# Copying the sums out behind tile 20, and finishing tiles 21 and 22 by plain scatters

**Profile.** One profiled execution on the slowest core, in us unless ns is written; L12 is line 12 of the kernel. 1 busy time (PEld: TensorE's weight loads), 2 busy tenths in 40 slices (PEclk: granted clock), 3 DMA queues, 4 the chain that ended last, 5 costly groups with the idle time before them and its releaser, 6 DMA issues. The chain is left out here.

```text
span 633.6 us, 10820 instructions
## 1 busy us (share of the span) xinstructions
PE 598.0 (94%) x4008; PEld 514.0 (81%) x4008; DVE 457.9 (72%) x803; ACT 336.0 (53%) x603; POOL 255.7 (40%) x313
## 2 busy tenths in 40 slices
PE   8999999899999999999999858999999999999993
PEld 7889988898889988996667646788888888888882
DVE  4867588767886697769888957776767767677750
ACT  4447522762367334554776652656565655657540
POOL 3317820784058433684454613123132332323312
PEclk9999999999999999999999977999999999999998
DMA  8988887899869647861000346999999999999933
GB/s 286 321 305 234 259 324 207 224 278 315 279 190 281 196 134 183 235 172 43 1 3 1 135 141 233 377 333 336 350 323 360 325 343 339 340 353 335 358 100 83
DMA packets 66035, 152.62 MB, mean 241 GB/s; under 512 B 7504, under 2 KB 47952, under 8 KB 55088
## 3 DMA queue, kind: packets, MB, share of 16 engines
q1 hardware_dynamic: 61568, 145.91, 68.8%
q0 software_dynamic: 4416, 6.03, 5.5%
HBM read 121.52 MB, written 31.46 MB: 241 GB/s over the span
## 5 line engine op out<-in xcount | busy, mean ns | idle before, releaser
L630 ACT ACTIVATE wide_high<-region_a 128x1024 fp32r<-128x1024 f32 (+1 forms) x108 | 105.6, 994 | 101.5 <-PE psum L1599 89.6
L1078 DVE TENSOR_TENSOR wide_low<-region_a,wide_high 128x1024 fp32r<-128x1024 f32 x92 | 112.2, 1221 | 64.0 <-ACT wide_high L630 64.0
L566 POOL TENSOR_TENSOR wide_low<-region_a,wide_high 128x512 fp32r<-128x512 f32 x64 | 82.4, 1290 | 18.4 <-ACT wide_high L630 14.4
L1616 PE MATMUL psum<-region_a,region_w 128*128 128x256 f32 x368 | 83.2, 379 | 0.3 <-ACT region_w L630 0.3
L1379 PE MATMUL psum<-turned_high,wide_low 128*128 128x256 f32 x256 | 79.6, 311 | 2.4 <-DVE turned_low L989 1.5
L1599 PE MATMUL psum<-wide_high,turned_low 128*128 128x512 f32 x184 | 77.9, 424 | 1.5 <-issue 0.8
L1616 PEld LDWEIGHTS psum<-region_a,region_w 128*128 128x128 f32 x368 | 69.6, 190 | 10.7 <-issue 0.5
L1379 PE MATMUL psum<-turned_high,wide_high 128*128 128x256 f32 x256 | 72.4, 283 | 0.0
L1379 PE MATMUL psum<-turned_low,wide_high 128*128 128x256 f32 x256 | 72.2, 282 | 0.0
L1599 PE MATMUL psum<-wide_high,turned_high 128*128 128x512 f32 x184 | 72.1, 392 | 0.0
L1599 PE MATMUL psum<-wide_low,turned_high 128*128 128x512 f32 x184 | 71.9, 391 | 0.0
(11 more groups left out here) (201 smaller groups left out, 1205.4 us busy)
## 6 DMA issues: line engine op xcount, KB each, us to landing
region_a<-turned_up SPq DMA_DIRECT2D x23, 2048.0 KB, 9.9
region_a<-turned_down SPq DMA_DIRECT2D x23, 1024.0 KB, 7.5
region_a<-ctx_dram SPq DMA_DIRECT2D x16, 1024.0 KB, 8.9
turned_up<-region_w SPq DMA_DIRECT2D x64, 256.0 KB, 4.2
region_w<-L_ffn_wg_dram SPq DMA_DIRECT2D x16, 512.0 KB, 6.4
region_w<-L_ffn_wu_dram SPq DMA_DIRECT2D x16, 512.0 KB, 6.1
region_w<-L_ffn_wd_dram SPq DMA_DIRECT2D x16, 512.0 KB, 5.8
turned_down<-region_w SPq DMA_DIRECT2D x32, 256.0 KB, 4.2
```

The costliest lines, as they stand in the source:

```text
L566: nc.gpsimd.tensor_tensor(val_lo[:, g % 4], ctx_sb[n][:, g * PAIR:(g + 1) * PAIR, :], val_hi[:, g % 4].bitcast(F32), ALU.subtract).then_in ...
L630: return nc.scalar.activation(dst, src, ACT.Copy)
L1078: nc.vector.tensor_tensor(w_lo[:, k % RING], group_of(k), w_hi[:, k % RING].bitcast(F32), ALU.subtract).then_inc(low_ready, 1)
L1616: last = nc.tensor.matmul(bank[6][:, 0:D], hidT[n][:, ic * P:(ic + 1) * P], rows, start=ic == 0, stop=ic == IC - 1)
```

**Old kernel.**

| what | value |
|---|---|
| median of 3 runs | 635.89 us (634.18 to 636.04) |
| the profiled execution | 635.36 us |
| its span in the trace | 633.6 us |
| TensorE (PE) busy | 94% of the span |
| VectorE (DVE) busy | 72% |
| ScalarE (ACT) busy | 53% |
| GpSimd (POOL) busy | 40% |
| granted TensorE clock, mean | 0.982 of full speed |

**Task.**

```python
def _moe_forward(x, gate_w, wg, wu, wd):          # 1024 tokens of 256, 8 experts of 1024, top 2
    logits = x_flat @ gate_w.T
    top_v, top_i = jax.lax.top_k(logits, K)
    probs = jax.nn.softmax(top_v.astype(jnp.float32), axis=-1).astype(logits.dtype)
    one_hot = jax.nn.one_hot(top_i, E, dtype=probs.dtype)
    combine = jnp.einsum('tk,tke->et', probs, one_hot)
    def body(acc, ws):
        wge, wue, wde, we = ws
        hidden = jax.nn.silu(x_flat @ wge.T) * (x_flat @ wue.T)
        return (acc + we[:, None] * (hidden @ wde.T), None)
    out, _ = jax.lax.scan(body, jnp.zeros_like(x_flat), (wg, wu, wd, combine))
...
x = x + _moe_forward(layernorm(x), ...)
```

**Patch.** Two tiles are taken out of the series of adding transfers. `sum_dram` is copied to the output when tile 20 has been added. GpSimd gathers the rows of `sum_dram` for the tokens of tiles 21 and 22; VectorE adds tile 21's result to its rows, and both tiles' rows are written into the output by plain indirect transfers, tile 22's after tile 21's. For a token that stands in both, tile 21's result is also added to tile 22's rows, by a product with a 128x128 matrix that is one where the tokens of two slots are equal. TensorE's order at the end becomes: half of tile 21's down product, the turns of tile 22's hidden rows, the other half, half of tile 22's down product (into another bank), the product with the matrix, and the other half.

```diff
@@ -44,6 +44,7 @@
 MATGROUPS = MAT // BANK
 SLOT_TILES = (TOK * TOPK + E * (P - 1)) // P
 SLOTS = SLOT_TILES * P
+ADDED = SLOT_TILES - 2
 SPARE = P
 PICKS = TOPK * TILES
 WARM = 5
@@ -136,6 +137,8 @@
         hid = [x3nT_f[:, n * INNER:(n + 1) * INNER] for n in range(2)]
         *xg, hidT0, hidT1, yt0, yt1, silu0, silu1 = cut(region_w, [D] * AHEAD + [INNER] * 2 + [D] * 2 + [INNER] * 2)
         hidT, yt, silu = [hidT0, hidT1], [yt0, yt1], [silu0, silu1]
+        _, last_tokens, same = cut(region_w, [4 * MAT - 2 * P, P, P])
+        before_last = sb("tokens_before_last", 1)
 
         xr_t = sb("residual", TILES * D)
         xr = xr_t[:, :].rearrange("p (t d) -> p t d", t=TILES)
@@ -279,7 +282,12 @@
         y_stored = [sem(f"y_stored{n}") for n in range(2)]
         sums_begun = sem("sums_begun")
         paused = sem("paused")
-        out_stored = sem("out_stored")
+        out_copied, rows_out = sem("out_copied"), sem("rows_out")
+        rows_back = [sem(f"rows_back{n}") for n in range(2)]
+        tokens_wide, tokens_turned, same_found = sem("tokens_wide"), sem("tokens_turned"), sem("same_found")
+        shared_done, shared_added, rows_added = sem("shared_done"), sem("shared_added"), sem("rows_added")
+        out_rows = out.rearrange("b n d -> (b n) d")
+        back = [xg[0], xg[AHEAD - 1]]
 
 
         rooms = [pv_done, scores_done, probs_turned, *w_stored, probsT_ready, scores_out, x1_ready]
@@ -376,7 +384,8 @@
             for i in range(2, len(small)):
                 load_weight(i, small_loaded)
             sp.wait_ge(first_consts, 1)
-            sp.dma_start(x3_dram[TOK:TOK + SPARE, :], zeros[0:SPARE, 0:D]).then_inc(zero_stored, 16)
+            for rows in (x3_dram, sum_dram):
+                sp.dma_start(rows[TOK:TOK + SPARE, :], zeros[0:SPARE, 0:D]).then_inc(zero_stored, 16)
             for k in range(2):
                 for h in range(2):
                     load_half(k, h)
@@ -440,10 +449,11 @@
 
 
             for n in range(2):
-                sp.wait_ge(y_stored[n], 16 * ((SLOT_TILES + 1 - n) // 2))
+                sp.wait_ge(y_stored[n], 16 * ((ADDED + 1 - n) // 2))
             sp.dma_start(out.rearrange("b (q r) d -> (b q) (r d)", q=P // BATCH),
-                         sum_dram[0:TOK, :].rearrange("(q r) d -> q (r d)", q=P)).then_inc(out_stored, 16)
-            sp.wait_ge(out_stored, 16)
+                         sum_dram[0:TOK, :].rearrange("(q r) d -> q (r d)", q=P)).then_inc(out_copied, 16)
+            sp.wait_ge(out_copied, 16)
+            sp.wait_ge(rows_out, 16 * (SLOT_TILES - ADDED))
 
 
         @block.gpsimd
@@ -608,14 +618,33 @@
                     in_=yt[n], in_offset=None, compute_op=ALU.add).then_inc(y_stored[n], 16)
 
             pool.wait_ge(rows_stored, 16 * DUOS)
-            pool.wait_ge(zero_stored, 16)
+            pool.wait_ge(zero_stored, 32)
             pool.wait_ge(tokens_ready, 1)
             for j in range(AHEAD):
                 gather_rows(j)
             for j in range(SLOT_TILES):
                 if 0 < j and j - 1 + AHEAD < SLOT_TILES:
                     gather_rows(j - 1 + AHEAD)
-                store_results(j)
+                if j < ADDED:
+                    store_results(j)
+            pool.wait_ge(xgT_ready, SLOT_TILES)
+            pool.wait_ge(y_stored[(ADDED - 1) % 2], 16 * ((ADDED + 1) // 2))
+            for n in range(SLOT_TILES - ADDED):
+                pool.indirect_dma_start(
+                    out=back[n], out_offset=None,
+                    in_=sum_dram, in_offset=bass.IndirectOffsetOnAxis(ap=token[:, ADDED + n:ADDED + n + 1], axis=0)).then_inc(rows_back[n], 16)
+
+            def scatter_out(j, rows):
+                pool.indirect_dma_start(
+                    out=out_rows, out_offset=bass.IndirectOffsetOnAxis(ap=token[:, j:j + 1], axis=0),
+                    in_=rows, in_offset=None, bounds_check=TOK - 1, oob_is_err=False).then_inc(rows_out, 16)
+
+            pool.wait_ge(out_copied, 16)
+            pool.wait_ge(rows_added, 1)
+            scatter_out(ADDED, back[0])
+            pool.wait_ge(rows_out, 16)
+            pool.wait_ge(y_ready, SLOT_TILES)
+            scatter_out(ADDED + 1, yt[(ADDED + 1) % 2])
 
 
         @block.scalar
@@ -1185,7 +1214,12 @@
                     dve.wait_ge(tokens_ready, 2)
                 if j > 1:
                     dve.wait_ge(y_stored[n], 16 * (j // 2))
-                nc.vector.tensor_scalar(yt[n], bank[6][:, 0:D], weight[:, j:j + 1], None, ALU.mult).then_inc(y_ready, 1)
+                if j < SLOT_TILES - 1:
+                    nc.vector.tensor_scalar(yt[n], bank[6][:, 0:D], weight[:, j:j + 1], None, ALU.mult).then_inc(y_ready, 1)
+                else:
+                    dve.wait_ge(shared_added, 1)
+                    nc.vector.scalar_tensor_tensor(out=yt[n], in0=bank[0][:, 0:D], scalar=weight[:, j:j + 1], in1=back[1],
+                                                   op0=ALU.mult, op1=ALU.add).then_inc(y_ready, 1)
 
             tile_xgT(0, 0)
             dve.wait_ge(weights_found, 1)
@@ -1203,8 +1237,21 @@
                 tile_hid(j, n, 1).then_inc(hid_ready, 1)
                 if j + 1 < SLOT_TILES:
                     low(4 * j + 6)
+                if j == 2:
+                    nc.vector.tensor_copy(before_last[:, :], token[:, ADDED:ADDED + 1])
+                    nc.vector.tensor_copy(last_tokens, token[:, ADDED + 1:ADDED + 2].broadcast_to([P, P])).then_inc(tokens_wide, 1)
+                if j == SLOT_TILES - 1:
+                    dve.wait_ge(tokens_turned, 1)
+                    nc.vector.tensor_scalar(same, bank[7][:, 0:P], before_last[:, :], None, ALU.is_equal).then_inc(same_found, 1)
                 if j > 0:
                     tile_y(j - 1, 1 - n)
+
+            dve.wait_ge(y_ready, ADDED + 1)
+            dve.wait_ge(rows_back[0], 16)
+            nc.vector.tensor_tensor(back[0], yt[ADDED % 2], back[0], ALU.add).then_inc(rows_added, 1)
+            dve.wait_ge(rows_back[1], 16)
+            dve.wait_ge(shared_done, 1)
+            nc.vector.tensor_tensor(back[1], back[1], bank[7][:, 0:D], ALU.add).then_inc(shared_added, 1)
             tile_y(SLOT_TILES - 1, 0)
 
 
@@ -1605,17 +1652,18 @@
                         if j + 1 < SLOT_TILES:
                             tile_turn(j + 1)
 
-            def tile_down(j, n):
+            def tile_down(j, n, part=range(IC), to=bank[6]):
                 pe.wait_ge(down_loaded[n], 16 * (j // 2 + 1))
-                if j > 0:
+                if 0 < j < SLOT_TILES - 1:
                     pe.wait_ge(y_ready, j)
-                for ic in range(IC):
+                for ic in part:
                     if ic % TPG == 0:
                         pe.wait_ge(hidT_ready, j * 2 + ic // TPG + 1)
                     rows = w_down[n].rearrange("p (a k q c r) -> p q k c a r", a=QUADS, k=KPI, q=QUADS, c=DC)[:, ic // KPI, ic % KPI]
-                    last = nc.tensor.matmul(bank[6][:, 0:D], hidT[n][:, ic * P:(ic + 1) * P], rows,
+                    last = nc.tensor.matmul(to[:, 0:D], hidT[n][:, ic * P:(ic + 1) * P], rows,
                                             start=ic == 0, stop=ic == IC - 1)
-                last.then_inc(y_done, 1)
+                    if ic == IC - 1:
+                        last.then_inc(y_done, 1)
 
 
             keep_warm(WARM_ROUTED[1])
@@ -1625,10 +1673,20 @@
             for j in range(SLOT_TILES):
                 n = j % 2
                 tile_up(j, n)
-                if j > 0:
+                if 0 < j < SLOT_TILES - 1:
                     tile_down(j - 1, 1 - n)
+            pe.wait_ge(xgT_ready, SLOT_TILES)
+            pe.wait_ge(tokens_wide, 1)
+            turn(bank[7][:, 0:P], last_tokens).then_inc(tokens_turned, 1)
+            tile_down(SLOT_TILES - 2, 1, range(TPG))
             turn_hid(SLOT_TILES - 1, 0)
-            tile_down(SLOT_TILES - 1, 0)
+            tile_down(SLOT_TILES - 2, 1, range(TPG, IC))
+            pe.wait_ge(silu_ready, 2 * SLOT_TILES)
+            tile_down(SLOT_TILES - 1, 0, range(TPG), bank[0])
+            pe.wait_ge(same_found, 1)
+            pe.wait_ge(y_ready, ADDED + 1)
+            nc.tensor.matmul(bank[7][:, 0:D], same, yt[ADDED % 2], start=True, stop=True).then_inc(shared_done, 1)
+            tile_down(SLOT_TILES - 1, 0, range(TPG, IC), bank[0])
 
 
 _INS = ["x", "ctx_1024", "L0_xattn_w1_w", "L0_xattn_w1_b", "L0_xattn_w2_w", "L0_xattn_w2_b", "L0_attn_q_w", "L0_attn_q_b",
```

**Forecast.** The last tile's chain was taken to set the end: with the 5.9 us copy moved off it and two plain scatters in series, the end moves from 633.6 to 629, 4.6 us less, giving 631.3 us, range 629.3 to 633.6.

**Effect.** Run time stayed within half a per cent, down by 0.43%.

| | before | after |
|---|---|---|
| median | 635.89 us (634.18 to 636.04, 5 runs) | 632.89 us (632.20 to 632.99, 5 runs) |
| ratio | | 0.9957, 95% interval 0.9942 to 0.9972 |
| the profiled execution, its span | 635.36 us, 633.6 us | 632.91 us, 631.1 us |
| start of tile 22's first product on TensorE | 607.89 us | 609.48 us |
| from there to the end of the span | 25.7 us | 21.6 us |

The account below looks back on a forecast made before the run.

Parts of the forecast that it names:

- the copy off the end: End of kernel: the 5.9 us copy of all sums leaves the last path, starting once tile 20's scatter-add has landed.
- The body ahead of the tail: Everything before the last tiles: left where it was, with no term for a shift.
- Copy and gathers: After tile 20's scatter-add: copy runs 613.8 to about 619.8 us; the two gathers beside it land at 620 and 621.5.
- the strongest way to a slower kernel: Tail: copy and gathers slow each other, both plain scatters land in 8.8 us, giving 640.7 us; chance of slower 0.04.
- The new order: TensorE, last two tiles: half products, turns and two small products end near 623.3 us instead of 622.95.
- the end behind the second scatter: End of kernel: two plain scatters in series, landing by 3.7 us each, at 624.6 and 628.4; the second sets the end.
- the forecast 629 us: End of the span: second scatter's landing with hand-overs, 629 instead of 633.6 us, 4.6 us less.
- Hand-overs: Tail, from a result to the transfer awaiting it: 0.6 us in all; they bring the end from 628.4 to 629.

**Why the prediction came out, and which of its terms were off.**

**The main cause: the copy off the end.** The prediction held that the copy of all sums, which ran alone in the last 5.9 us, moves under the last two tiles, and that two plain scatters in series take the place of scatter-add and copy: the end 4.6 us earlier, 631.3 us. Measured were 632.89 us, 3.0 less than before, and in the profiles the stretch from tile 22's first product on TensorE to the end fell from 25.7 to 21.6 us, by 4.1. The cause is shown: with only the copy put back behind tile 22's result the kernel took 640.81 us, and its stretch 30.1 us. With the copy left out altogether the stretch stayed at 21.6, so the early copy costs nothing at the end.

**The body ahead of the tail.** The prediction left everything ahead of the tail where it was. In the changed kernel's profile tile 22's first product was 1.6 us later, which hides part of the gain there. The change's early parts alone in the kernel before (a second store of zeros and two copies of token numbers) took 635.73 us against 635.75, so they are not the reason; variants of the changed kernel with the same code ahead of the tail reached that point anywhere from 607.2 to 609.5 us. The kernel before varied too: its 20 runs beside four of the five experiments took 634.64 to 640.54 us. Two variants with a tail of nearly the same length, one without the copy and one with an added transfer on SyncE, measured 632.04 and 631.86 us against 635.75, gains of 3.7 and 3.9 us. What makes the body vary was not found out.

**Copy and gathers: the copy right, the gathers half.** The copy was put at 613.8 to 619.8 us and ran from 615.7 to 621.0. Moved by the 1.6 us by which tile 22's products began later in that profile (609.48 against 607.89), that is 0.4 early at the end. The gathers of sums were put at 620 and 621.5; moved by the same 1.6 these are 621.6 and 623.1, and they landed at 621.6 and 621.9, the second 1.2 us early. What the prediction named as the strongest way to a slower kernel, that copy and gathers slow each other, came true for the gathers alone: beside the copy they landed in 4.1 and 5.1 us, without it or with it late in 2.6 and 2.7, while the copy took 5.3 us beside them and 5.3 alone. The slower gathers held up the first scatter by 0.5 us, and the end by nothing, since tile 22's result was awaited anyway.

**TensorE: a little too dear.** The new order, in which halves of the last two tiles' down products and two small products alternate, was to end 0.35 us later. From tile 22's first product to the last down product it took 15.0 us in the changed kernel and 15.1 before: 609.48 to 624.52, and 607.89 to 622.95. The two added products cost about 0.5 us, and the wait for the hidden rows ahead of the last down product, 0.34 us before, is gone.

**The step that failed: the end behind the second scatter.** Each scatter was to land after 3.7 us, the shortest adding one of before, and the second landing was to be the end. (Two such landings from 620.8 make 628.2; the prediction said 628.4.) Two things were wrong, in opposite directions. The plain scatters landed in 2.1 us; they wrote no row at all, as the last section shows. And the landing was not the end: GpSimd's closing drain, a DRAIN instruction at the end of that engine's program, lasted 5.2 us, to 630.9, while SyncE had seen the landing and was through at 628.2. The drain had been in the profile before, from 623.5 to 629.6 us, under the copy; the sum had no term for it. (The 5.9 us it gave the copy were 5.5 to its landing and 0.4 to the end of the span.) That the drain sets the end is shown twice: with 1.7 us more work on SyncE behind the last landing the stretch grew by 0.2 us only, to 21.8, and without the second scatter the drain and the end came earlier, with a stretch of 18.7 us. What the drain waits for in this time is not shown. That the forecast 629 us, moved by the 1.6 us to 630.6, nearly meets the measured end at 631.1 is luck. The second scatter started 0.3 us earlier than forecast, it landed in 1.6 us less, and 0.7 us of hand-overs and rounding that the forecast set behind it did not come; that makes 2.6 us, and the 3.1 us from its landing to the end of the span, which the forecast lacked, outweigh them by 0.5.

**Hand-overs.** A hand-over is the time from a result to the start of the transfer that waits for it. They were to take 0.6 us in all. From the addition of tile 21's rows to the first scatter it took 0.9 us (622.03 to 622.95), from tile 22's result to the second 0.9 (625.03 to 625.93), and without the copy, where nothing else could release the second, again 0.9 (624.94 to 625.83). Before, with a small GpSimd operation between the wait and the transfer, it was 0.4 (623.47 to 623.90); whether that operation makes the difference was not tested.

**What to carry to other kernels.**

When a long transfer leaves the end of a kernel, look at what it hid, the other engines' closing instructions among it: an engine whose last act is an indirect transfer can end the span after everything has landed. A transfer of the whole result can start while the last parts are still computed, if those parts are written again afterwards; what it is worth is read from a shared point near the end, on the engine that sets the pace there, since a body that varies by 2 us covers half of a gain of 4.1 us.

**What the runs showed of the hardware that was not expected.**

- GpSimd's closing drain took 5.21 us behind a plain indirect transfer, in the changed kernel and in three variants (5.213, 5.210, 5.210, 5.210), 5.14 with one scatter fewer, and 6.08 and 5.91 behind the adding scatter of the kernel before and of its variant; SyncE's took 7 ns in the changed kernel. The Trainium skill, page "VectorE: DVE Perf Modes", section "The DRAIN you can't avoid", gives the boilerplate drains of a program's preamble and postamble as about 12 ns, constant, on all five engines. Whether the closing drains here are of that kind no run shows; SyncE's is near that figure, and GpSimd's, TensorE's (3.1 us) and VectorE's (0.5 us) are not, and for this kernel the measurement decides.
- An indirect transfer's row in the timeline ends before its landing: the second scatter's at 626.93, its landing at 628.0. The Trainium skill, page "Perfetto Trace Analysis", section "DMA Instruction — SWDGE (GPSIMD)", says that the row's end is that of the making of descriptors and not of the data's movement; the trace agrees in that the landing came 1.1 us later.
- The gathers of sums landed in 4.1 and 5.1 us beside the copy, and in 2.6 and 2.7 us where no copy ran beside them.
- The plain scatters landed in 2.1 us and wrote no row. View of the transfers of the kernel after, of the stretch from 622 to 632 us, which holds both scatters; then a line of the same view of the kernel before, from 623 to 634 us, which holds the last adding one:

```profile
DMA packets 97, 0.01 MB, mean 1 GB/s; under 512 B 96, under 2 KB 96, under 8 KB 96
...
q0 software_dynamic: 96, 0.00, 0.6%
```

```profile
q0 software_dynamic: 144, 0.13, 10.5%
```

That is 48 packets for each plain scatter, all under 512 B, where a row of 256 numbers of 4 bytes has 1,024; the last adding scatter of before moved 144 packets and 0.13 MB, 128 rows of that size. Slots without a token carry the number of a spare row, which the plain scatter's bound leaves out and the adding one wrote to, so tiles 21 and 22 hold no token with this input. The times of the changed tail are those of two empty tiles. What the scatters, and with them the end, would take with tokens in these tiles was not measured.
